# Prologue and last two pairs of a transformer block: zeros on TensorE, another order of modulation, folds and first projections, and output scaling moved to VectorE

## Chip, cores and metric

The kernel runs on one core of a Trainium2 chip. The metric is the time of one execution on the device, in microseconds; for the kernel before it is the median of 3 runs. One further execution was taken with the hardware profiler; all rows below are from it.

## The reference

One block with adaptive layer norm (T = 1024 tokens, D = 256, 16 heads of 128, window of 64 keys, LoRA of rank 16 on q, k, v and o; 8 experts of 176 with the best 2 taken, and one shared expert):

```python
mod = (silu(c) @ wmod).reshape(6, 1, D)
sa, ca, ga, sb, cb, gb = mod
ga, gb = sign(ga) * max(|ga|, 0.25), sign(gb) * max(|gb|, 0.25)
h = layernorm(x) * (1 + ca) + sa
h = rmsnorm(h) * norm_w
Q, K, V = (h @ W.T + h @ A.T @ B.T / 16 for q, k, v)   # Q, K rotated
out = softmax(Q @ K.T / sqrt(128) + window_mask) @ V
x = x + ga * (h_before_rmsnorm + out @ Wo.T + out @ oA.T @ oB.T / 16)
h = layernorm(x) * (1 + cb) + sb
x = x + gb * (top-2-of-8 experts(h) + shared expert(h))
```

## The kernel before, in words

**Tiling.** Heads are worked in 8 pairs. The attention of a pair has 4 units (2 heads times 2 halves of 512 tokens), each with its own PSUM bank (banks 0 to 3, `UNIT_BANK`). Products that need all of float32's precision are made from a high and a low part of each operand, as three products (`three`, L1089). The weights of a pair get their LoRA term folded in (`fold` on VectorE, L791), then a high part from ScalarE (`hi_of_weights`, L561) and a low part from GpSimd (`lo_of_weights`, L273). The output weights are folded (`fold_wo`), multiplied by the gate (`gate_wo` on GpSimd, L281) and split too (`hi_of_wo`, L586; `lo_of_wo`, L425).

**Order.** Each engine runs its own list, in order, and an instruction that waits holds all behind it. Six pairs run in a loop (`PE_STEP`, `ACT_STEP`, `DVE_STEP`, `POOL_STEP`, L31 to L48), the last two by the lists of the tail (L53 to L78), where 0 is the second last pair and 1 the last. In a step, pair p attends while the weights, q, k and v of pair p + 1 are made. The kinds of entries: S score products of two units; M mask and maximum (VectorE); E exponentials (ScalarE); T transposes of the probabilities, and their copies; N reciprocals of the row sums; O products with the values, and on ScalarE their scaling by the reciprocals; X transposes of the outputs, and their high parts; XL the low parts (VectorE); W output projection, and on VectorE its addition to `res`. For the next pair: G and P LoRA products and their folds; Q projections of q and k (QA VectorE's two products with the rotation tables, QB GpSimd's two sums of four); V values; PG, PH, PL gate, high and low part of the output weights. Behind the last pair: ZV variance, ZR root, ZN normalising, Z transposes, ZH their copies and high parts by ScalarE (`keep_z`, `hi_of_z`), ZL low parts, U high parts of the up weights.

**Banks for the next pair.** Q, V, G and P products go round a ring of four banks (`RING_BANK`, L183; `AHEAD`, L84, is the order in the prologue). A product waits until what lay there four places before was taken (`fill_kept`).

**Prologue.** SP issues the loads (L306 to L351). TensorE makes the rows of the first modulation (L1150), the LoRA products of pair 0, transposes of h (`turn_h`), the first four projections, the other modulation products (columns for the second norm, rows for the gates; L1184 to L1193), then values, LoRA products of pair 1 and the other projections (L1194 to L1210). VectorE normalises h and takes all this up (L880 to L915), with the gates made behind two rotations (`keep_gates`, L912). GpSimd starts when all of h is normalised (L449) and does low parts, rotations, the gating of the output weights, and the first part of the residual (L449 to L480). ScalarE ends its prologue with three copies of values, the high part of the output weights and that of LoRA weights (L615 to L618). The transfer of the values to their shifted copy waits for the last copy of values (L348 to L351). Score products of the first pair wait for rotations 1 and 3 (`rotated`, L1209).

**After the tail** the feed-forward part runs over 14 chunks, twice (L1357 on); its first products wait for the low parts of z and for the last addition of the output projection (L1358, L1360).

## Time and profile before

| what | us |
|---|---|
| median of 3 runs (477.02 to 478.32) | 477.54 |
| the profiled execution | 476.65 |
| its span, first to last instruction | 474.6 |
| TensorE busy in the span | 436.9 (92%) |
| VectorE busy | 284.5 (60%) |
| ScalarE busy | 250.4 (53%) |
| GpSimd busy | 232.3 (49%) |

TensorE has the largest share, but a share is a mean over stages with different limits, so each stage is read by itself. An idle time names the instruction that ended it as the trace sees it. The granted clock is given as a share of 2.4 GHz; 0.50 is 1.2 GHz. Times are counted from the start of the span. A row of busy time by stretch has start and end, length, then busy us and number of instructions of TensorE's products, its weight loads, VectorE, ScalarE and GpSimd, then the granted clock, the DMA's share and GB/s. A row in order of time has start, duration, engine, line, operation, written and read tiles, shapes, count, and in brackets the idle time before it with what ended it.

### The profile page before, as it was taken

Reading aid. Unit: us, or ns where it says so; the run is one execution under the profiler, and the core shown is the slowest. Engines: PE = TensorE matmul, PEld = TensorE weight load, DVE = VectorE, ACT = ScalarE, POOL = GpSimd, SP = SyncE. Lnnn points to the kernel's source line nnn. Section 1 sums busy time; section 2 is a strip of 40 time slices with the busy share of each in tenths; the row PEclk is TensorE's granted clock in tenths of the full one; section 3 lists DMA queues with packets and bytes.
Section 4 is the critical chain, followed back from the end, with each engine's and each line's share of the span. In section 5 each row is a group of like instructions: output and inputs, shape, how many; then the busy total and the mean of one; then the engine's idle time right before and its main releaser. Section 6 shows DMA issues by size and latency. Waiting matters only on the chain.

```text
span 474.6 us, 10327 instructions
## 1 busy us (share of the span) xinstructions
PE 436.9 (92%) x3813; PEld 383.0 (81%) x3815; DVE 284.5 (60%) x525; ACT 250.4 (53%) x691; POOL 232.3 (49%) x179
## 2 busy tenths in 40 slices
PE   3499799999999999999999997877999999999994
PEld 1388689889889888888889886767987888888884
DVE  3977746666666666566566556636666454554453
ACT  3432556466566466566466455575666545544441
POOL 0079797555555555555555526201245565555541
PEclk9589979999999999999999999997999999999999
DMA  8820330510510510520520310061023333333311
GB/s 243 311 69 29 90 118 2 142 67 1 137 67 0 134 71 0 127 77 0 122 83 0 84 40 0 3 180 48 1 78 95 101 115 109 94 108 93 101 55 45
DMA packets 17336, 38.45 MB, mean 81 GB/s; under 512 B 2400, under 2 KB 8672, under 8 KB 16864
## 3 DMA queue, kind: packets, MB, share of 16 engines
q1 hardware_dynamic: 17168, 38.13, 27.4%
q8 instruction: 15, 0.25, 0.2%
q14 instruction: 9, 0.07, 0.0%
q10 hardware_dynamic: 144, 0.00, 0.0%
HBM read 29.21 MB, written 1.05 MB: 64 GB/s over the span
## 4 chain that ended last, share of the span: by engine, by line
PE 71%; DVE 12%; POOL 6%; ACT 5%; issue 4%; DMA 1%; SPq 0%; DVEq 0%; ACTq 0%; POOLq 0%
PE bank L1096 45%; PE bank L1352 7%; PE bank L1272 6%; PE bank L1244 6%; PE bank L1255 3%; DVE o_lo L954 2%; PE bank L1284 1%; ACT probs L664 1%; PE bank L1337 1%; POOL w_lo L276 1%; PE bank L1114 1%; DVE small L764 1%; DMA x_sb<-in_x 1%; DVE rot_a L818 1%; DVE rot_b L816 1%
## 5 line engine op out<-in xcount | busy, mean ns | idle before, releaser
L1096 PE MATMUL bank<-hi_t,w_hi 128*128 128x512 f32 x240 | 97.5, 406 | 3.0 <-issue 3.0
L1096 PE MATMUL bank<-lo_t,w_hi 128*128 128x512 f32 x240 | 95.2, 397 | 0.0
L1096 PE MATMUL bank<-hi_t,w_lo 128*128 128x512 f32 x240 | 94.6, 394 | 0.0
L506 POOL TENSOR_TENSOR w_lo<-w_raw,w_hi 128x640 fp32r<-128x640 f32 x28 | 44.2, 1579 | 65.4 <-ACT w_hi L644 65.3
L664 ACT ACTIVATE probs<-probs,neg_max 128x128 f32<-128x128 f32 x128 | 49.5, 391 | 30.5 <-DVE neg_max L945 30.5
L1096 PEld LDWEIGHTS bank<-hi_t,w_hi 128*128 128x128 f32 x240 | 45.9, 191 | 12.0 <-issue 4.7
L276 POOL TENSOR_TENSOR w_lo<-w_raw,w_hi 128x512 fp32r<-128x512 f32 x23 | 29.7, 1290 | 52.2 <-ACT w_hi L564 25.5
L1096 PEld LDWEIGHTS bank<-hi_t,w_lo 128*128 128x128 f32 x240 | 45.7, 190 | 10.3
L1096 PEld LDWEIGHTS bank<-lo_t,w_hi 128*128 128x128 f32 x240 | 46.1, 192 | 6.7
L581 ACT ACTIVATE v_sb<-bank 128x512 f32<-128x512 f32 x32 | 18.9, 592 | 52.6 <-PE bank L1096 52.6
L1096 PE MATMUL bank<-wo_hi,o_hi 128*128 128x256 f32 x128 | 38.7, 302 | 6.5 <-DVE o_lo L954 6.5
L942 DVE TENSOR_TENSOR probs<-bank,mask_sb 128x512 f32<-128x512 f32 x32 | 22.0, 686 | 37.8 <-PE bank L1244 37.8
L678 ACT ACTIVATE o_norm<-bank,row_inv 128x128 f32<-128x128 f32 x128 | 34.7, 382 | 16.4 <-PE bank L1272 16.3
L437 POOL TENSOR_TENSOR q_t<-rot_a 128x512 f32<-128x512 f32 x16 | 20.6, 1284 | 38.6 <-DVE rot_a L818 37.4
L1096 PE MATMUL bank<-w_hi,hi_t 128*128 128x256 f32 x128 | 37.6, 294 | 0.0
L961 DVE TENSOR_TENSOR res<-bank,res 128x512 f32<-128x512 f32 x32 | 22.0, 691 | 25.3 <-PE bank L1096 25.0
L1096 PE MATMUL bank<-wo_lo,o_hi 128*128 128x256 f32 x128 | 37.2, 291 | 0.0
L988 DVE TENSOR_TENSOR rot_b<-rot_a,bank 128x512 f32<-128x512 f32 x25 | 17.2, 688 | 33.2 <-ACT rot_a L702 33.0
L1096 PE MATMUL bank<-wo_hi,o_lo 128*128 128x256 f32 x128 | 37.1, 290 | 0.0
L513 POOL TENSOR_TENSOR wo_lo<-wo_raw,wo_hi 128x256 fp32r<-128x256 f32 x28 | 25.0, 894 | 24.6 <-ACT wo_hi L698 24.4
L1096 PE MATMUL bank<-w_lo,hi_t 128*128 128x256 f32 x128 | 36.1, 282 | 0.0
L1096 PE MATMUL bank<-w_hi,lo_t 128*128 128x256 f32 x128 | 36.1, 282 | 0.0
(147 smaller groups left out, 1171.5 us busy)
## 6 DMA issues: line engine op xcount, KB each, us to landing
w_raw<-in_w_up SPq DMA_DIRECT2D x28, 320.0 KB, 2.9
w_raw<-in_w_qkv SPq DMA_DIRECT2D x8, 768.0 KB, 6.1
v_off<-v_sb SPq DMA_DIRECT2D x7, 512.0 KB, 6.0
wo_raw<-in_w_down SPq DMA_DIRECT2D x28, 128.0 KB, 2.0
lora_raw<-in_lora_pairs SPq DMA_DIRECT2D x9, 384.0 KB, 4.5
v_off<-v_sb SPq DMA_DIRECT2D x7, 448.0 KB, 4.0
wo_raw<-in_w_o SPq DMA_DIRECT2D x8, 256.0 KB, 6.0
v_off<-in_w_mod SPq DMA_DIRECT2D x2, 512.0 KB, 4.9
```

Of the source, the lines that this page charges most:

```text
L276: eng.tensor_tensor(out=w_lo[:, slot, :, cols], in0=w_raw[:, slot, :, cols], in1=w_hi[:, slot, :, cols].bitcast(f32), op=ALU.subtract) \
L437: pool.tensor_tensor(out=place(n, slot, 0), in0=rot_a[:, s, 0], in1=rot_a[:, s, 1], op=ALU.subtract).then_inc(rotated, 1)
L506: pool.tensor_tensor(out=w_lo[:, s % 2, 0, 0:UPW], in0=raw_up(s), in1=w_hi[:, s % 2, 0, 0:UPW].bitcast(f32), op=ALU.subtract) \
L513: pool.tensor_tensor(out=wo_lo[:, s % 2, 0], in0=raw_down(s), in1=wo_hi[:, s % 2, 0].bitcast(f32), op=ALU.subtract) \
L664: last = act.activation(probs[:, n % 2, b * 128:b * 128 + 128], probs[:, n % 2, b * 128:b * 128 + 128], ACT.Exp, bias=neg_max[:, n % 2, b: ...
L678: last = act.activation(o_norm[:, n % 2, b * 128:b * 128 + 128], result[:, b * 128:b * 128 + 128], ACT.Identity, scale=row_inv[:, n % 2, b ...
L942: dve.tensor_tensor(out=probs[:, n % 2], in0=UNIT_BANK[n][:, :], in1=mask_sb[:, n // 2], op=ALU.add).then_inc(masked, 1)
L961: dve.tensor_tensor(out=view, in0=UNIT_BANK[n][:, :], in1=view, op=ALU.add).then_inc(w_added, 1)
L1096: last = pe.matmul(dst, lhs(a, at), rhs(b, at), start=n == 1, stop=n == 3 * len(contraction), **more)
L1244: last = pe.matmul(UNIT_BANK[2 * n + h][64 * c:64 * c + 64, b * 128:b * 128 + 128], q_t[rows, slot, ab, q0:q0 + 64], k_t[rows, slot, ab, q ...
L1272: last = pe.matmul(result[64 * c:64 * c + 64, b * 128:b * 128 + 128], probs_t[:, n % 2, q0:q0 + 64], source[:, slot, group * 4 + b, head * ...
L1352: last = pe.matmul(dst, o_parts[a][:, slot, b * 128:b * 128 + 128], wo_parts[w][:, slot, 0], start=False, stop=True, skip_group_check=True)
```

## The change

Five things. (1) TensorE multiplies zeros (the padding of `k_t`) in three places of the prologue. (2) The other modulation products go ahead of the first projections, their loads ahead of the rotation tables, their columns into bank 3, while the last transpose of h goes to bank 2. (3) The orders of the prologue change: ScalarE's second root behind its copies of the rows; its high part of the output weights and of the LoRA weights ahead of the last two copies of values; VectorE's folds and gates ahead of rotations 4 to 7; GpSimd's gating and low part of the output weights between its last two rotations; the second group of values earlier. (4) The lists of the tail change. (5) In the last pair VectorE scales the outputs (OS), and of the first half of z VectorE makes the high parts (ZI) and ScalarE only the copies (ZK).

```diff
-PE_TAIL = [(0, "S", 0), (0, "Q", 0), (0, "Q", 1), (0, "V", 0), (0, "T", 0), (0, "Q", 2), (0, "T", 1),
-           (0, "V", 1), (0, "O", 0), (0, "O", 1), (0, "S", 1), (0, "P", 0), (0, "Q", 3), (0, "X", 0),
-           (0, "X", 1), (0, "Q", 4), (0, "Q", 5), (0, "W", 0), (0, "W", 1), (0, "T", 2), (0, "T", 3),
-           (0, "O", 2), (0, "O", 3), (1, "S", 0), (0, "Q", 6), (0, "X", 2), (0, "X", 3), (0, "Q", 7),
-           (0, "W", 2), (0, "W", 3), (0, "V", 2), (1, "T", 0), (1, "T", 1), (0, "V", 3), (1, "O", 0),
-           (1, "O", 1), (1, "S", 1), (1, "X", 0), (1, "X", 1), (1, "W", 0), (1, "W", 1), (1, "T", 2),
-           (1, "T", 3), (1, "O", 2), (1, "O", 3), (1, "X", 2), (1, "X", 3), (1, "Z", 0), (1, "Z", 1),
-           (1, "W", 2), (1, "W", 3)]
-ACT_TAIL = [(0, "A", 0), (0, "E", 0), (0, "E", 1), (0, "V", 0), (0, "T", 0), (0, "T", 1), (0, "V", 1),
-            (0, "O", 0), (0, "O", 1), (0, "X", 0), (0, "X", 1), (0, "PH", 0), (0, "E", 2), (0, "E", 3),
-            (0, "T", 2), (0, "T", 3), (0, "O", 2), (0, "O", 3), (1, "E", 0), (0, "X", 2), (0, "X", 3),
-            (1, "E", 1), (0, "V", 2), (1, "T", 0), (1, "T", 1), (0, "V", 3), (1, "O", 0), (1, "O", 1),
-            (1, "X", 0), (1, "X", 1), (1, "E", 2), (1, "E", 3), (1, "T", 2), (1, "T", 3), (1, "U", 0),
-            (1, "ZR", 0), (1, "O", 2), (1, "O", 3), (1, "X", 2), (1, "X", 3), (1, "ZH", 0),
-            (1, "ZH", 1), (1, "U", 1)]
+PE_TAIL = [(0, "S", 0), (0, "Q", 0), (0, "Q", 1), (0, "V", 0), (0, "T", 0), (0, "Q", 2),
+           (0, "T", 1), (0, "V", 1), (0, "O", 0), (0, "O", 1), (0, "S", 1), (0, "P", 0),
+           (0, "Q", 3), (0, "X", 0), (0, "X", 1), (0, "Q", 4), (0, "Q", 5), (0, "W", 0),
+           (0, "W", 1), (0, "T", 2), (0, "T", 3), (0, "Q", 6), (0, "O", 2), (0, "O", 3),
+           (1, "S", 0), (0, "X", 2), (0, "X", 3), (0, "Q", 7), (0, "W", 2), (0, "W", 3),
+           (0, "V", 2), (1, "T", 0), (1, "T", 1), (1, "S", 1), (1, "O", 0), (1, "O", 1),
+           (0, "V", 3), (1, "X", 0), (1, "X", 1), (1, "T", 2), (1, "W", 0), (1, "W", 1),
+           (1, "T", 3), (1, "O", 2), (1, "O", 3), (1, "X", 2), (1, "X", 3), (1, "Z", 0),
+           (1, "Z", 1), (1, "W", 2), (1, "W", 3)]
+ACT_TAIL = [(0, "A", 0), (0, "E", 0), (0, "E", 1), (0, "V", 0), (0, "T", 0), (0, "T", 1),
+            (0, "V", 1), (0, "O", 0), (0, "O", 1), (0, "E", 2), (0, "X", 0), (0, "X", 1),
+            (0, "E", 3), (0, "PH", 0), (0, "T", 2), (0, "T", 3), (0, "O", 2), (0, "O", 3),
+            (0, "X", 2), (0, "X", 3), (1, "E", 0), (1, "E", 1), (0, "V", 2), (1, "T", 0),
+            (1, "T", 1), (1, "E", 2), (0, "V", 3), (1, "X", 0), (1, "X", 1), (1, "T", 2),
+            (1, "E", 3), (1, "T", 3), (1, "U", 0), (1, "ZR", 0), (1, "X", 2), (1, "X", 3),
+            (1, "ZK", 0), (1, "ZK", 1), (1, "U", 1)]
 DVE_TAIL = [(0, "M", 0), (0, "M", 1), (0, "QA", 0), (0, "QA", 1), (0, "N", 0), (0, "N", 1),
-            (0, "QA", 2), (0, "M", 2), (0, "M", 3), (0, "P", 0), (0, "QA", 3), (0, "XL", 0),
-            (0, "XL", 1), (0, "QA", 4), (0, "QA", 5), (0, "N", 2), (0, "W", 0), (0, "W", 1),
-            (0, "N", 3), (1, "M", 0), (1, "M", 1), (0, "QA", 6), (0, "XL", 2), (0, "XL", 3),
+            (0, "QA", 2), (0, "M", 2), (0, "M", 3), (0, "P", 0), (0, "XL", 0), (0, "XL", 1),
+            (0, "QA", 3), (0, "QA", 4), (0, "N", 2), (0, "QA", 5), (0, "N", 3), (0, "W", 0),
+            (0, "W", 1), (0, "QA", 6), (1, "M", 0), (0, "XL", 2), (0, "XL", 3), (1, "M", 1),
             (0, "QA", 7), (0, "W", 2), (0, "W", 3), (1, "N", 0), (1, "N", 1), (1, "M", 2),
-            (1, "M", 3), (1, "XL", 0), (1, "XL", 1), (1, "W", 0), (1, "W", 1), (1, "N", 2),
-            (1, "N", 3), (1, "ZV", 0), (1, "ZN", 0), (1, "XL", 2), (1, "XL", 3), (1, "ZL", 0),
+            (1, "OS", 0), (1, "OS", 1), (1, "M", 3), (1, "XL", 0), (1, "XL", 1), (1, "N", 2),
+            (1, "W", 0), (1, "W", 1), (1, "N", 3), (1, "ZV", 0), (1, "OS", 2), (1, "OS", 3),
+            (1, "ZN", 0), (1, "XL", 2), (1, "XL", 3), (1, "ZI", 1), (1, "ZI", 0), (1, "ZL", 0),
             (1, "ZL", 1), (1, "W", 2), (1, "W", 3)]
-POOL_TAIL = [(0, "A", 0), (0, "QB", 1), (0, "QB", 3), (0, "PG", 0), (0, "PL", 0), (0, "QB", 5),
+POOL_TAIL = [(0, "A", 0), (0, "QB", 1), (0, "PG", 0), (0, "QB", 3), (0, "PL", 0), (0, "QB", 5),
              (0, "QB", 7)]
...
-AHEAD = [("G", 0), ("G", 1), ("G", 2), ("Q", 0), ("Q", 1), ("Q", 2), ("Q", 3), ("V", 0), ("P", 0),
-         ("G1", 0), ("G1", 1), ("G1", 2), ("V", 1), ("Q", 4), ("Q", 5), ("V", 2), ("Q", 6), ("Q", 7),
+AHEAD = [("G", 0), ("G", 1), ("G", 2), ("Q", 0), ("Q", 1), ("Q", 2), ("Q", 3), ("V", 0), ("V", 1),
+         ("P", 0), ("G1", 0), ("G1", 1), ("G1", 2), ("Q", 4), ("Q", 5), ("V", 2), ("Q", 6), ("Q", 7),
          ("V", 3)]
...
-        H_BANK = bank[4], bank[2], bank[0], bank[3]
+        H_BANK = bank[4], bank[2], bank[0], bank[2]
...
             sp.dma_start(nw_sb, norm_w).then_inc(ld_norm, 16)
+            sp.dma_start(wm_sb[:, :, 3 * D:5 * D], w_mod[:, :, 3 * D:5 * D]).then_inc(ld_mod_b, 16)
+            for at in (2 * D, 5 * D):
+                sp.dma_start(wm_sb[:, :, at:at + D], w_mod[:, :, at:at + D]).then_inc(ld_mod_c, 16)
             for dst, src in ((cos_sb[:, :], cos_t), (sin_sb[:, :], sin_t)):
...
-            rotate(ahead("Q", 5), 5, 0)
-            rotate(ahead("Q", 7), 7, 0)
             pool.wait_ge(mod_kept, 4)
             gate_wo(pool, ahead("P", 0), 1, 0)
+            rotate(ahead("Q", 5), 5, 0)
             lo_of_wo(1, 0)
+            rotate(ahead("Q", 7), 7, 0)
...
+            sd_before(0)
             act.wait_ge(mod_ready, 1)
...
+            sd_before(1)
...
             keep_values(ahead("V", 0), 0, 0)
+            keep_values(ahead("V", 1), 1, 0)
             for m in range(3):
                 hi_of_weights(ahead("G1", m), 1, m)
-            for n in range(1, 4):
-                keep_values(ahead("V", n), n, 0)
             hi_of_wo(1, 0)
-            split_lora_hi(2, FILLS_AHEAD)
+            split_lora_hi(2, ahead("G1", 2)[4])
+            keep_values(ahead("V", 2), 2, 0)
+            keep_values(ahead("V", 3), 3, 0)
...
-            dve.wait_ge(mod_ready, 2)
...
             fold_wo(ahead("P", 0), 16, 0)
             for m in range(3):
                 fold(ahead("G1", m), 16, 1, m)
+            dve.wait_ge(mod_ready, 2)
...
+            keep_gates()
             turn(ahead("Q", 4), 2, 4)
             turn(ahead("Q", 5), 2, 5)
-            keep_gates()
...
+                    if kind == "OS":
+                        dve.wait_ge(o_ready, unit + 1)
+                        dve.wait_ge(summed, unit + 1)
+                        dve.tensor_tensor(
+                            out=o_norm[:, n % 2].rearrange("p (b d) -> p b d", b=4),
+                            in0=UNIT_BANK[n][:, :].rearrange("p (b d) -> p b d", b=4),
+                            in1=row_inv[:, n % 2].rearrange("p (b o) -> p b o", o=1)
+                            .broadcast_to([128, 4, 128]), op=ALU.mult).then_inc(o_kept, 1)
+                    if kind == "ZI":
...
+                        dve.tensor_scalar(out=hi_t[:, n, 0:512], in0=FILL_BANK[n][:, :],
+                                          scalar1=mod_c[:, 1, n:n + 1], scalar2=mod_c[:, 0, n:n + 1],
+                                          op0=ALU.mult, op1=ALU.add).then_inc(z_hi, 1)
...
+            def keep_clock(n):
+                for _ in range(n):
+                    pe.matmul(bank[1][0:WIN, 0:WIN], k_t[:, 0, 0, 0:WIN], k_t[:, 0, 1, 0:WIN],
+                              start=True, stop=True)
+
+            pe.wait_ge(zeroed, 1)
+            keep_clock(22)
             pe.wait_ge(ld_mod_a, 16)
             pe.wait_ge(c_spread, 1)
             modulation(bank[0][:, :], 0, 512).then_inc(mod_ready, 1)
+            keep_clock(20)
...
                 last.then_inc(filled, 1)
+            keep_clock(14)
             pe.wait_ge(ld_id, 16)
...
             turn_h(0)
             turn_h(1)
+            pe.wait_ge(ld_mod_b, 16)
...
+            last.then_inc(mod_ready, 1)
+            pe.wait_ge(ld_mod_c, 32)
+            modulation(bank[1][:, 0:D], 2 * D, D)
+            modulation(bank[1][:, D:2 * D], 5 * D, D).then_inc(mod_ready, 1)
             pe.wait_ge(w_lo_done, 1)
             pe.wait_ge(h_lo, 2)
             project(ahead("Q", 0), 0, 0)
...
             values(ahead("V", 0), 0, 0)
+            values(ahead("V", 1), 0, 1)
             pe.wait_ge(all_lo, 1)
```

## Rows read from the trace of the kernel before

**Rows 1.** busy time of each engine in two stretches (start and end, length, busy us)
```profile
89.70:125.50 35.80, 35.53 (x377) 31.66 (x376) 23.32 (x40) 21.66 (x67) 18.94 (x15) 1.00 0.25 70
268.70:336.20 67.50, 57.33 (x652) 51.34 (x652) 37.88 (x73) 37.96 (x125) 16.31 (x14) 0.95 0.20 58
```

**Rows 2.** chain of waits, first pair into second (start, us, what)
```profile
74.11 4.38 PE bank L1096 x36
...
89.77 1.91 PE bank L1244 x64
...
125.57 1.91 PE bank L1244 x64
```

**Rows 3.** TensorE in order of time, prologue (start, us, line, operation, idle before)
```profile
5.42 3.78 PE L1105 MATMUL bank<-v_off,v_sb 128*128 128x512 f32 x4 [5.42 <-DMA v_off<-in_w_mod]
...
18.91 1.94 PE L1169 MATMUL bank<-id_sb,q_t 128*128 128x128 f32 x8 [3.09 <-DVE q_t L851]
23.80 0.77 PE L1096 MATMUL bank<-hi_t,w_hi 128*128 128x512 f32 x1 [2.95 <-issue]
...
33.38 1.97 PE L1105 MATMUL bank<-v_off,v_sb 128*128 128x256 f32 x8
...
47.86 1.98 PE L1244 MATMUL bank<-k_t,q_t 64*64 64x128 f32 x64
```

**Rows 4.** TensorE's waits in the last two pairs (total us, times, longest)
```profile
PE bank L1096 <- DVE o_lo L954: 4.9, 3, 3.1
```

**Rows 5.** busy time and granted clock (PEclk) in three stretches of the tail
```profile
291.60:295.00 3.40, 0.84 (x7) 0.60 (x7) 1.54 (x4) 3.40 (x18) 3.09 (x3) 1.00 0.00 0
320.60:324.00 3.40, 3.40 (x19) 3.40 (x18) 0.83 (x2) 0.00 (x0) 0.00 (x0) 0.52 0.15 51
330.60:334.00 3.40, 3.40 (x18) 3.28 (x17) 2.07 (x3) 2.92 (x5) 0.00 (x0) 0.51 0.00 0
```

**Rows 6.** GpSimd in order of time, prologue and first pair
```profile
26.56 2.65 POOL L276 TENSOR_TENSOR w_lo<-w_raw,w_hi 128x512 fp32r<-128x512 f32 x2 [25.51 <-DVE q_t L851]
...
31.77 2.35 POOL L444 TENSOR_TENSOR lora_p<-lora_raw,lora_p 32x1024 fp32r<-32x1024 f32 x1
...
49.61 1.29 POOL L437 TENSOR_TENSOR k_t<-rot_a 128x512 f32<-128x512 f32 x1 [3.03 <-DVE rot_a L818]
...
54.21 1.29 POOL L427 TENSOR_TENSOR wo_lo<-wo_raw,wo_hi 128x512 fp32r<-128x512 f32 x1 [0.81 <-ACT wo_hi L588]
...
67.53 1.30 POOL L437 TENSOR_TENSOR q_t<-rot_a 128x512 f32<-128x512 f32 x1
```

**Rows 7.** ScalarE in order of time, prologue
```profile
53.44 0.63 ACT L588 ACTIVATE wo_hi<-wo_raw 128x512 fp32r<-128x512 f32 x1 [4.88 <-POOL wo_raw L284]
```

**Rows 8.** VectorE in order of time, prologue and first pair
```profile
11.70 1.67 DVE L826 SCALAR_TENSOR_TENSOR res<-x_sb,small,v_sb 128x256 f32<-128x256 f32 x4 [0.82 <-ACT v_sb L559]
...
72.53 1.28 DVE L954 TENSOR_TENSOR o_lo<-bank,o_hi 128x512 fp32r<-128x512 f32 x2
```

**Rows 9.** DMA issues of the first 75 us (KB each, median us to landing)
```profile
sin_sb<-in_sin_t SPq DMA_DIRECT2D x1, 512.0 KB, 10.2
```

**Rows 10.** VectorE in order of time, last pair
```profile
315.22 0.69 DVE L942 TENSOR_TENSOR probs<-bank,mask_sb 128x512 f32<-128x512 f32 x1 [6.70 <-PE bank L1244]
...
326.44 1.34 DVE L770 TENSOR_SCALAR small<-small 128x4 f32<-128x4 f32 x1
...
336.21 0.69 DVE L961 TENSOR_TENSOR res<-bank,res 128x512 f32<-128x512 f32 x1 [0.42 <-PE bank L1096]
```

**Rows 11.** TensorE in order of time, last pair
```profile
319.29 0.36 PE L1096 MATMUL bank<-wo_hi,o_hi 128*128 128x256 f32 x1 [3.08 <-DVE o_lo L954]
```

**Rows 12.** ScalarE in order of time, second last pair
```profile
291.06 0.63 ACT L588 ACTIVATE wo_hi<-wo_raw 128x512 fp32r<-128x512 f32 x1 [5.07 <-POOL wo_raw L284]
```

**Rows 13.** chain of waits, second last pair (values, then output products of two units)
```profile
277.37 1.43 PE bank L1096 x12
278.80 1.90 PE bank L1272 x32
```

41 lines of the change are left out of this document (19 added, 22 removed).

## Prediction

> **What bounds the kernel now.** I read busy time by stretch first, then the chain of waits, then each engine's instructions in order of time. In the middle TensorE is never free: from one pair's first score products to the next pair's is 35.80 us (89.77 to 125.57), and it is busy for 35.53 us of that [rows 1, 2]. The change leaves that loop alone, so it can gain only ahead of it and behind it. The first pair's scores start at 47.86 and the second's at 89.77, 41.91 us later [rows 2, 3]: 6.1 us more than a step of the loop takes, lost on the way in. The way out is the last two pairs: from 268.7 to 336.2 TensorE is busy for 57.33 of 67.50 us [rows 1], so 10.2 us are waits, the largest share of it (4.9) for the low part of the outputs from VectorE [rows 4]. Two stretches of 3.4 us there have a granted clock of 0.52 and 0.51, that is 1.2 in place of 2.4 GHz [rows 5]; at half speed they hold half the work, so both together cost 3.4 us. An order without waits could win 13.6 us in the tail.
>
> **GpSimd sets the prologue.** Its queue starts at 26.56, when VectorE has normalised h, and runs on until the loop's first rotation at 67.53 with two breaks: 3.03 us for the last rotation's products from VectorE and 0.81 us for ScalarE's high part of the output weights [rows 6]. ScalarE in turn stood 4.88 us behind GpSimd's gating of those weights [rows 7], and the first exponentials, for which TensorE waits, stand behind that in its queue.
>
> **The prologue, part by part.**
> - ScalarE copies the modulation rows ahead of its second root. VectorE waited 0.82 us for these copies [rows 8]. Now only its own reciprocal (0.1) is ahead: it goes on at 10.98 in place of 11.70, and all that follows, GpSimd's start with it, is 0.72 us earlier: 25.84.
> - Zeros on TensorE: 22, 20 and 14 products of 64x64. No row shows one. Below it lie the score products of this shape, 64 records in 1.98 us, so 0.06 for the two records of a product, with several side by side; above it two transposes of 128 columns at half the clock, 0.24 us each (8 in 1.94) [rows 3], so 0.49. I take half of that, as the columns are half: 0.24. The first 22, begun at 1.1 us, end at 6.4 (2.4 to 11.9). The first modulation behind them took 3.78 us, where as many columns later took 1.97, so it ran at half the clock [rows 3]. It ends at 8.4 if the zeros raise the clock, at 10.2 if not, and its copies (0.7) are done by 10.9. Cost and gain are nothing, VectorE's statistics being the cover until 10.8. Where that cover is gone, at 0.49 each, the copies end at 14.6 and the 34 other zeros push the transposes of h by another 0.7: 4.3 us lost.
> - The other modulation products (1.97 us for the rows, and about as much for the columns ahead of them) go ahead of the first projections, into the 2.95 us ahead of 23.80 in which TensorE waits for VectorE [rows 3]. SP issues their weights' loads in the queue's place of the rotation tables, which landed 10.2 us after issue, at 16.3 [rows 9]; the products come at 19.2 and end at 23.0. The tables land some 3 us later than now, 6 us before their use. At half the clock the products end near 26, which GpSimd's queue still covers.
> - VectorE puts the folds ahead of the gates, and both ahead of the second half's rotations. The folds wait for GpSimd's low part that ended at 34.12 [rows 6], now 33.4; four folds and four gate instructions at 0.69 [rows 10], 0.6 more for copies and gaps, end at 39.5. GpSimd comes to the gating at 43.0. So neither break of [rows 6] is left: gating to 44.4, a rotation to 47.0, low part to 48.3, the last rotation to 50.9, its products ready at 44.9. The queue is 0.72 + 3.03 + 0.81 = 4.56 us ahead, and the loop's first rotation starts at 63.0.
> - ScalarE's high part of the output weights goes ahead of the last two copies of values. These wait for the gating until 44.4 and are done at 47.2; the transfer of values, behind them, lands near 54. TensorE begins the pair at 44.1, has the exponentials (from 48.7) before it needs them, and its first output products at 54.9.
> - Late next: VectorE's fifth rotation step waits for the loop's first GpSimd rotation (2.5 us, to 65.5), takes 1.3 (two instructions), and the low parts behind it 1.28 [rows 8]: 68.1. Then the first output projection starts, which was at 74.11 [rows 2]. TensorE is there at 65.1 and waits 3.0 us. Behind it each engine has slack again. **Prologue: 6.0 us.**
> - After a wait of 3.08 us for the same low part, TensorE resumed at 319.29 [rows 11], and 1.3 us later the clock was at half for 3.4 us [rows 5]. So I take one such stretch here: back 1.7 us. It is not sure: from 291.6 to 295.0 TensorE was busy for 0.84 of 3.40 us, and the clock stayed at 2.4 GHz [rows 5].
>
> **The tail** (counted from its old start). ScalarE waited 5.07 us for the gating ahead of the exponentials of units 2 and 3 [rows 12]. Now GpSimd gates before its second rotation, and these exponentials stand ahead of the high part: the first projection starts at 287.9, and the last pair's first scores at 295.0. Its second scores go ahead of its output products and start at 305.0. They need the last rotation; its VectorE step is queued behind two masks and two low parts, and GpSimd ends it at 304.9: no slack. The scores end at 306.9. VectorE then has mask and maximum (1.4), the two scalings taken from ScalarE (0.69 each: no row has one; the mask is nearest, as it too reads a bank and one operand of SBUF [rows 10]; ScalarE's rows would give more), another mask and maximum, and two low parts: 6.0 us, to 313.0. TensorE has the output products (1.90), values (1.43) [rows 13] and three groups of four transposes (0.44 each, half of [rows 3]'s): a wait of 1.4. Projections and output products take it to 318.2. VectorE's variance took 1.34 us in its last instruction beside GpSimd's low part [rows 10], and meets it again. Scalings, normalising and low parts leave waits of 1.9, 0.2, 1.2 and 0.5 us. The last projection ends at 326.5, VectorE's last add at 327.6, which was at 336.9 [rows 10]. The Z copies given to VectorE (0.69 each) run beside ScalarE's other two and take nothing from TensorE. **Tail: 9.3 us** at full clock; the feed-forward part follows, unchanged.
>
> TensorE is idle for 3.8 of the 5.5 us from 318.2 on, with transposes between, and before 330.6 it was much the same [rows 5]; no row says whether transposes hold the clock. The Trainium skill (TensorE: Matmul & The Clock Gate, Part 4: PE-mode transpose) says that they don't count as busy time the way other products do; by that rule the tail falls to the half clock once more, and the time is the second rival's.
>
> **Sum.** 6.0 - 1.7 + 9.3 = 13.6 us. The profiled execution took 476.65 (span 474.60), 0.9 under the median of 477.54. The change makes it 463.0 on its own scale and **463.9** on the median's.
>
> **Rivals.**
> - No half clock in the first pair: 462.2. For it stands the stretch of 291.6, against it the 3.08 us wait. 0.17.
> - Half clock in the tail too, 1.7 more: 465.6. 0.20.
> - Zeros at their upper price, 4.3 more: 468.2. Against it, their columns are half a transpose's. 0.12.
> - The tail makes its own waits, since the last rotation has no slack and all behind it is VectorE's: 2 us left there, 4.3 in the prologue: 471.2. 0.06.
> - The orders only move the waits about, and the change doesn't do what it says: 477.5. 0.03.
> - Slower: TensorE's queue now stands still at the modulation weights ahead of the first projection. Each us of landing after 23 delays everything behind, and from 36.5 on the 13.6 are gone. At four times the tables' 10.2 us, from an issue near 7.5, it is 48.3: 489. Against it, the tables landed in that same place by 16.3 [rows 9]. 0.03.
>
> **How the numbers follow.** The forecast has 0.39. From 459.5 to 470.0 lie the first four cases, 0.88; the lower end leaves 2.7 us for zeros that cost their lower price and waits that I counted twice, the upper end is wider because an order on paper errs towards too early. About 0.3% (1.4 us) is what a measurement of this kernel can tell from no change: faster 0.94, same 0.03, slower 0.03.
>
> **What would show it.** Right: first scores near 44, GpSimd without a break from 25.8 to 63, the first output projection near 68 behind a wait of 3 us, a tail of 58 us with some 5 us of waits. Wrong: TensorE waiting for modulation weights; a first modulation that ends after 10.5; the last pair's second scores waiting over 1 us for GpSimd; a step of the loop that isn't 35.8.

## The result and the profile after

The changed kernel takes **464.48 us** (median of 4 runs, 463.76 to 466.93) where the kernel before, beside it, takes 477.37: a ratio of 0.9737, 95% interval 0.9718 to 0.9756. The profiled execution took 464.87, its span is 463.1 (before 476.65 and 474.6). TensorE is now busy for 95% of the span.

The prologue first: TensorE in order of time (start, duration, line, operation, idle before), then busy time and granted clock (PEclk) of stretches of it.

```profile
1.10 4.06 PE L1176 MATMUL bank<-k_t 128*64 128x64 f32 x44 [1.10 <-POOL k_t L424]
5.31 1.98 PE L1129 MATMUL bank<-v_off,v_sb 128*128 128x512 f32 x4
7.22 2.55 PE L1176 MATMUL bank<-k_t 128*64 128x64 f32 x40
...
18.95 1.84 PE L1214 MATMUL bank<-small,v_off 128*128 128x1 f32 x16
20.66 3.42 PE L1129 MATMUL bank<-v_off,v_sb 128*128 128x256 f32 x8
23.51 0.99 PE L1120 MATMUL bank<-hi_t,w_hi 128*128 128x512 f32 x1
...
44.67 1.98 PE L1280 MATMUL bank<-k_t,q_t 64*64 64x128 f32 x64
...
68.68 0.43 PE L1120 MATMUL bank<-wo_hi,o_hi 128*128 128x256 f32 x1 [2.88 <-DVE o_lo L963]
```

```profile
14.40:17.30 2.90, 2.90 (x26) 2.53 (x25) 2.87 (x10) 2.26 (x10) 0.00 (x0) 0.50 1.07 380
17.30:21.00 3.70, 3.54 (x33) 3.41 (x32) 3.38 (x9) 0.89 (x3) 0.00 (x0) 0.96 1.04 333
21.00:24.50 3.50, 3.50 (x10) 2.79 (x9) 2.35 (x6) 2.86 (x12) 0.00 (x0) 0.51 0.94 320
68.90:72.10 3.20, 3.20 (x16) 3.20 (x16) 2.02 (x4) 0.92 (x2) 2.40 (x3) 0.50 0.00 0
```

The first modulation takes 1.98 us where it took 3.78 [rows 3]: the zeros raise the clock for it. They do not hold it. The granted clock is 0.50 from 14.4 to 17.3 and 0.51 from 21.0 to 24.5, so the modulation's rows take 3.42 in place of 1.97. The first scores are at 44.67 (47.86 before), the first output projection at 68.68 (74.11) behind a wait of 2.88 us, and then comes the half clock (1.2 GHz, a granted clock of 0.50): the 36 products that took 4.38 [rows 2] take 6.05.

The kernel before had a half clock in its first pair too, and a longer one: TensorE waited 2.53 us for the exponentials, and the clock was 0.51 from 57.8 to 64.6.

```profile
58.13 1.11 PE L1255 MATMUL bank<-id_sb,probs 128*128 128x128 f32 x4 [2.53 <-ACT probs L664]
...
57.80:64.60 6.80, 6.05 (x26) 4.61 (x28) 0.86 (x4) 3.50 (x14) 6.64 (x4) 0.51 0.57 212
```

After, TensorE doesn't wait there, and the clock is 1.00 from 46 to 68. So the change removed one such stretch and put a shorter one behind the low parts; of the two, the prediction's sum names only the second.

The chain of waits shows both, the second pair's scores 3.79 earlier than before, and an unchanged step of 35.81:

```profile
68.68 6.05 PE bank L1120 x36
...
85.98 1.91 PE bank L1280 x64
...
121.79 1.91 PE bank L1280 x64
```

GpSimd's queue runs without a break to the loop's first rotation, 4.04 us earlier than in [rows 6]:

```profile
43.56 1.30 POOL L286 TENSOR_TENSOR wo_raw<-wo_raw,mod_b 128x512 f32<-128x512 f32 x1
44.94 1.28 POOL L439 TENSOR_TENSOR q_t<-rot_a 128x512 f32<-128x512 f32 x1
...
63.49 1.29 POOL L439 TENSOR_TENSOR q_t<-rot_a 128x512 f32<-128x512 f32 x1
```

The tail, as TensorE's waits from the second last pair on (total us, times, longest), then VectorE, and then the clock near its end:

```profile
PE bank L1120 <- DVE o_lo L963: 1.6, 2, 1.3
PE bank L1257 <- DVE q_t L788: 1.3, 1, 1.3
PE bank L1320 <- DVE o_norm L985: 1.1, 1, 1.1
```

```profile
315.14 0.17 DVE L778 TENSOR_SCALAR small<-small 128x4 f32<-128x4 f32 x1
315.22 1.29 DVE L985 TENSOR_TENSOR o_norm<-bank,row_inv 128x512 f32<-128x512 f32 x2
316.88 0.18 DVE L783 RECIPROCAL small<-small 128x4 f32<-128x4 f32 x1 [0.37 <-ACT small L630]
...
323.32 1.28 DVE L970 TENSOR_TENSOR res<-bank,res 128x512 f32<-128x512 f32 x2
```

```profile
314.00:318.00 4.00, 2.11 (x24) 1.45 (x20) 3.52 (x14) 3.23 (x5) 1.53 (x1) 1.00 0.61 223
318.00:322.00 4.00, 3.46 (x19) 3.47 (x20) 3.13 (x6) 1.39 (x2) 0.00 (x0) 0.58 0.24 82
```

In the tail the low parts of the outputs cost 1.6 us of waiting where they cost 4.9 [rows 4]. VectorE's last add ends at 324.60 (336.90, [rows 10]). From VectorE's first mask of the second last pair to that end the tail now takes 57.60 us, where it took 66.14: 8.54 less. One stretch at half the clock is left in it.

Where the 11.5 us of the two spans are: 3.76 ahead of the tail (that first mask starts at 267.00, before 270.76), 8.54 in it, and 0.8 given back behind it (138.5 us from the last add to the end, before 137.7), in a further stretch at half the clock near 336, at code that the change leaves alone.

### The profile page after: what moved, and what is told of

The parts are those of the page before. It is cut to its first block, busy times and chain, and to the rows that moved or that the text cites. A ratio compares the mean times of both kernels' runs of the same rounds, so it can differ in the third digit from the quotient of the medians.

```text
span 463.1 us, 10545 instructions
## 1 busy us (share of the span) xinstructions
PE 441.3 (95%) x3925; PEld 389.4 (84%) x3927; DVE 287.2 (62%) x531; ACT 244.6 (53%) x673; POOL 233.2 (50%) x179
## 4 chain that ended last, share of the span: by engine, by line
PE 76%; DVE 9%; POOL 6%; ACT 3%; DMA 2%; issue 2%; SPq 0%; DVEq 0%; ACTq 0%; POOLq 0%
PE bank L1120 48%; PE bank L1388 8%; PE bank L1280 6%; PE bank L1308 6%; PE bank L1291 3%; DVE o_lo L963 2%; DMA w_raw<-in_w_up 1%; PE bank L1373 1%; PE bank L1138 1%; DMA x_sb<-in_x 1%; PE bank L1320 1%; POOL res L478 1%; POOL w_lo L278 1%; DVE rot_b L824 1%; DVE small L772 1%
## 5 line engine op out<-in xcount | busy, mean ns | idle before, releaser
L684 ACT ACTIVATE o_norm<-bank,row_inv 128x128 f32<-128x128 f32 x112 | 30.5, 384 | 17.2 <-PE bank L1308 17.2
L824 DVE SCALAR_TENSOR_TENSOR rot_a<-bank,cos_sb 128x512 f32<-128x512 f32 x32 | 22.0, 688 | 23.9 <-POOL q_t L441 14.2
```

The lines of the kernel that those rows point to most:

```text
L684: last = act.activation(o_norm[:, n % 2, b * 128:b * 128 + 128], result[:, b * 128:b * 128 + 128], ACT.Identity, scale=row_inv[:, n % 2, b ...
L824: dve.scalar_tensor_tensor(out=by_cos, in0=of[0], scalar=scale, in1=cos_sb[:, half:half + 512], op0=ALU.mult, op1=ALU.mult)
```

## The experiments

My theory after this reading: the parts add up; the zeros and the modulation's place are covered; what is left in the prologue hangs on the queues of GpSimd and VectorE ahead of the first output projection; the scaling by VectorE is needed in the tail. All runs are shown together, times beside the kernel before at 477.4 to 477.5. "First scores" is the start of TensorE's first score products, "pair 2" the start of VectorE's first mask of the second pair, "tail" runs from that mask of the second last pair to VectorE's last add, both from the profiled execution alone.

| kernel | median (range), us | ratio, 95% interval | first scores | pair 2 | tail |
|---|---|---|---|---|---|
| before | 477.37 (477.02 to 478.32) | 1 | 47.86 | 91.71 | 66.14 |
| after | 464.48 (463.76 to 466.93) | 0.9718 to 0.9756 | 44.67 | 87.92 | 57.60 |
| no_zeros | 465.0 (463.4 to 468.8) | 0.9717 to 0.9776 | 47.53 | 87.34 | 59.46 |
| prologue_alone | 474.85 (471.87 to 475.92) | 0.9911 to 0.9958 | 44.85 | 88.09 | 67.49 |
| tail_alone | 469.35 (467.53 to 471.39) | 0.9801 to 0.9834 | 49.65 | 93.90 | 58.08 |
| rotations_first | 465.76 (465.0 to 469.02) | 0.9746 to 0.9799 | 44.87 | 90.40 | 56.81 |
| xl_first | 460.8 (460.33 to 461.67) | 0.9631 to 0.9664 | 44.85 | 85.39 | 56.86 |
| res_vector | 463.63 (463.34 to 466.23) | 0.9701 to 0.9746 | 44.73 | 86.94 | 57.78 |
| scale_scalar | 467.77 (466.23 to 469.05) | 0.9767 to 0.9810 | 46.15 | 88.05 | 59.88 |
| busy_tail | 465.3 (464.33 to 465.98) | 0.9718 to 0.9756 | 44.98 | 89.35 | 56.60 |
| xl_no_zeros | 462.9 (461.82 to 464.04) | 0.9671 to 0.9698 | 48.67 | 86.79 | 58.32 |
| xl_busy | 461.95 (459.97 to 462.61) | 0.9643 to 0.9685 | 44.85 | 84.66 | 56.72 |
| xl_busy_loads | 462.27 (460.3 to 463.23) | 0.9650 to 0.9690 | 48.52 | 87.18 | 56.92 |
| modulation_late | 467.7 (465.69 to 470.24) | 0.9774 to 0.9823 | 49.16 | 88.92 | 57.84 |

Runs of one kernel lie up to 5.4 us apart, all those of the kernel before 2.3 (476.9 to 479.2). The profiled executions show one reason: the same instructions get half-clock stretches in some executions and not in others. Read together, the 14 profiled executions show it in three places.

- First pair, from 43 us to the second pair. In seven executions TensorE had a wait of 2.4 us or more there (2.44 to 2.97 for the low parts in after, prologue_alone, scale_scalar and busy_tail, 2.53 and 2.54 for the exponentials in before and tail_alone, 5.26 in rotations_first), and each was followed by half the clock. In the other seven no wait was over 1.81, and the clock stayed at 1.00.
- Tail in the new order. Without a half-clock stretch it took 56.6 to 56.9 us (five executions), with one 57.6 or more (seven).
- From the last add to the end. It took 137.7 us without such a stretch (before, rotations_first, res_vector), 138.5 with one (eight executions), 140.1 or 140.2 with one twice as long (no_zeros, xl_busy, modulation_late), though no edit is meant to change this part.

So one trace can differ from another by a few us that the edit didn't make, and each time below is read together with its trace.

**prologue_alone and tail_alone.** The change in two halves.

To after, for prologue_alone, with the four tail lists of before:

```diff
-                    if kind == "ZK":
+                    if kind == "ZH":
...
-                    if kind == "OS":
...
-                    if kind == "ZI":
```

To before, for tail_alone, the same lines the other way, with the four tail lists of after.

> The kernel after with the tail of before (its lists for the last two pairs, outputs and Z scaled by ScalarE as before). My theory: the two parts add up, and the prologue is worth the 3.8 us by which the tail began earlier in the trace of after: 473.6. Rival: the prologue is worth the 6.0 us of the forecast and the half clock's 1.7 is not a part of it (471.4). Second rival: the tail's order needs the earlier start, and the prologue alone gives under 2 us (475.5 or more).

> The kernel before with the new tail alone (new lists for the last two pairs, outputs scaled by VectorE, Z's high parts on VectorE). My theory: 8.5 us shorter from the first scores of the last pair but one to VectorE's last add, so 468.9, with the same waits as in the tail of after: 1.3 us ahead of the last pair's first output projection and 1.1 and 1.3 around the transposes. Rival: a part of the tail's gain comes from the loop handing over earlier, and the tail alone gives 7 or less (470.4 or more).

The tail alone gives 8.1 us (469.35) and 8.06 in its trace, near the 8.5 expected. Its waits are not those expected: behind the 1.3 us ahead of the first output projection there is one of 2.4 ahead of the last output transposes and none for z, as VectorE's variance fell beside GpSimd's low part (1.45 us for its last instruction; 0.17 in after). Its prologue is that of the kernel before, and still its second pair began 2.19 later (93.90), so by this much two executions of one prologue can differ. The prologue alone gives 2.6 by the medians, between my theory and the second rival; by its ratio 2.0 to 4.2, which holds the 3.8. Its trace has the 3.6 us ahead of the tail (91.71 to 88.09), and then the old tail took 1.35 more than in the kernel before. The gains by ratio, 0.65% and 1.83%, sum to 2.48%, against 2.63% of the whole: within the intervals they add up. By the medians alone it is 2.6 and 8.1 us against 12.9.

**no_zeros.** What the 56 products are worth.

```diff
-            keep_clock(22)
...
-            keep_clock(20)
...
-            keep_clock(14)
```

> The kernel after without its 56 products of zeros. My theory: they raise the clock for the first modulation only (1.98 us where it was 3.78), and VectorE's statistics cover that, since its scaling of h can't start before 10.8 either way; so the time stays within 0.5 us of 464.5, the first scores within 0.3 us of 44.67, and GpSimd's queue begins within 0.2 us of 25.70. Rival: the products keep TensorE's clock up until the first projections; without them the modulation's rows and the first projections run later and the time grows by 1.5 to 3 us, to 466 to 467.5.

The time is the expected one, the steps are not. TensorE of this run in order of time:

```profile
4.88 3.78 PE L1129 MATMUL bank<-v_off,v_sb 128*128 128x512 f32 x4 [4.88 <-DMA v_off<-in_w_mod]
...
17.73 1.94 PE L1193 MATMUL bank<-id_sb,q_t 128*128 128x128 f32 x8 [0.80 <-DVE q_t L859]
19.46 3.41 PE L1203 MATMUL bank<-small,v_off 128*128 128x1 f32 x16
22.73 3.76 PE L1129 MATMUL bank<-v_off,v_sb 128*128 128x256 f32 x8
25.93 0.99 PE L1120 MATMUL bank<-hi_t,w_hi 128*128 128x512 f32 x1
```

All of it is at half speed, and the first scores come 2.86 us later, not within 0.3. VectorE scales h at 10.52 all the same, so the first modulation is covered as the prediction says; the later modulation is not. But the wait ahead of the first output projection shrinks to 1.8 us, no half clock follows (4.55 for the 36 products), and the second pair begins 0.58 earlier than in after. In these two traces the zeros win 2.86 us, and the wait and the half clock behind it take them back. That the zeros bring the first scores forward is seen in more than one trace: of the nine executions with them and with the order of after, seven have the first scores at 44.7 to 45.0, one at 46.15 and one at 48.52; the two without have them at 47.53 and 48.67. This execution took 467.77, 2.8 over its kernel's median, with half-clock stretches twice as long as after's in the tail and behind it.

**rotations_first.** GpSimd's order ahead of the loop undone.

```diff
+            rotate(ahead("Q", 5), 5, 0)
+            rotate(ahead("Q", 7), 7, 0)
             pool.wait_ge(mod_kept, 4)
             gate_wo(pool, ahead("P", 0), 1, 0)
-            rotate(ahead("Q", 5), 5, 0)
             lo_of_wo(1, 0)
-            rotate(ahead("Q", 7), 7, 0)
```

> The kernel after with GpSimd's two last rotations put back ahead of its gating of the output weights. Theory A (GpSimd's queue sets the start of the first output projection, whatever ScalarE does): the gating comes at 48.7, the break of 0.8 us for ScalarE's high part is back, the loop's first rotation starts at 64.3 in place of 63.5, and the time is 465.3. Theory B (ScalarE's place in the chain sets it): its exponentials wait behind the gating, start 3 to 4 us later than 48.9, TensorE stands 2.5 to 3 us more at the transposes of the probabilities, and the time is 467.0 to 468.

The mechanism is theory B's, the time theory A's. TensorE's longest wait in the first pair is now

```profile
PE bank L1120 <- ACT v_sb L586: 5.3, 1, 5.3
```

behind ScalarE's last copies of values, which stand behind its wait for the gating; the first exponentials start at 53.96, 5.1 later. A half clock comes there (0.50 from 51.0 to 56.8). But TensorE then arrives at the first output projection without a wait, its 36 products take 4.38, and the second pair is 2.48 us late. The profiled tail and what follows it had no half clock (56.81 and 137.7), so the two profiled executions differ by less, 0.9, and the medians by 1.3, with overlapping intervals. In this trace the order of after is worth 2.5 us at the second pair; in the time it is not clear of noise, and the wait in part only changes its place.

**xl_first.** The place of the low parts in VectorE's loop order.

```diff
-            ("QA", 3), ("M", 2), ("M", 3), ("P", 0), ("QA", 4), ("XL", 0), ("XL", 1), ("G", 1),
+            ("QA", 3), ("M", 2), ("M", 3), ("P", 0), ("XL", 0), ("XL", 1), ("QA", 4), ("G", 1),
```

> The kernel after with VectorE's two low parts put ahead of its fifth rotation step in the loop's order (as the new tail does). Theory: the first pair's low parts no longer stand behind GpSimd's first rotation; they start when ScalarE's high parts are done (66.0 in the trace of after) and the first output projection starts near 66.8 in place of 68.68, behind a wait of 1.0 us that is followed by no half clock: 1.9 and 1.7 us less, 461.0. If the half clock comes all the same: 462.6. Rival: in the steady loop the fifth rotation, now 1.3 us later, makes TensorE wait in each pair, a step grows over 35.8, and the time is 464.5 or more.

460.8, 3.7 us under after: this beats both kernels, and its interval and after's are apart. Its chain has no half clock behind the first output projection, and a step of 35.73:

```profile
67.66 4.54 PE bank L1120 x36
...
83.45 1.91 PE bank L1280 x64
...
119.18 1.91 PE bank L1280 x64
```

The projection starts 1.0 us earlier, not 1.9 (66.8 was expected), as ScalarE's high parts came later too: VectorE waited 0.69 for them. The rest of the 2.5 us at the second pair is the 6.05 that is now 4.54. Five steps of the loop give 0.4, and 0.74 come from the tail, which in this execution had no half clock, with the transposes and waits of after:

```profile
314.00:318.00 4.00, 2.44 (x20) 1.97 (x19) 3.88 (x9) 2.09 (x5) 0.22 (x1) 1.00 0.29 88
318.00:322.00 4.00, 4.00 (x28) 3.62 (x27) 3.93 (x9) 1.12 (x2) 1.91 (x1) 1.00 0.00 0
```

**res_vector.** The queue of GpSimd shortened.

```diff
-                pool.tensor_tensor(out=view, in0=view, in1=per_column(mod_b, 0, 4),
-                                   op=ALU.mult).then_inc(res_done, 1)
...
+                dve.tensor_tensor(out=view, in0=view, in1=per_column(mod_b, 0, 4),
+                                  op=ALU.mult).then_inc(res_done, 1)
```

> The kernel after with the two products of the residual with the gates moved from GpSimd to VectorE, behind its last rotation step of the prologue. Theory (GpSimd's queue sets the first output projection): its queue is 4.8 us shorter, the loop's first rotation starts at 58.7, VectorE's fifth rotation step doesn't wait (1.2 us), the projection starts at 67.5 behind a wait of 1.7 us, and as the wait of 1.8 us in the run without zeros was followed by no half clock, none comes here: 1.2 and 1.7 us less, 461.6. With a half clock 463.3. Rival: VectorE's first masks, 1.1 us later, make TensorE wait at the first transposes of the probabilities, and the time is 464.5 or more.

0.85 faster than after by the medians, with overlapping intervals: inconclusive in time. GpSimd's rotation came 2.94 us earlier (60.55), not 4.8, and VectorE's first masks 2.83 later (49.52), because

```profile
45.17 4.43 DVE L923 TENSOR_TENSOR res<-res,mod_b 128x1024 f32<-128x1024 f32 x2
```

takes 2.2 us a product, and GpSimd beside it takes longer too:

```profile
44.99 1.28 POOL L439 TENSOR_TENSOR q_t<-rot_a 128x512 f32<-128x512 f32 x1
46.24 2.27 POOL L441 TENSOR_TENSOR q_t<-rot_b 128x512 f32<-128x512 f32 x1
```

The projection started at 69.21, later than in after, and the second pair still 0.98 earlier, since the wait was 1.5 us and no half clock followed it. As VectorE was late as well, this run doesn't tell alone how far GpSimd's queue set the projection.

**scale_scalar.** Outputs of the last pair scaled by ScalarE again.

```diff
 ACT_TAIL:
-            (1, "T", 1), (1, "E", 2), (0, "V", 3), (1, "X", 0), (1, "X", 1), (1, "T", 2),
-            (1, "E", 3), (1, "T", 3), (1, "U", 0), (1, "ZR", 0), (1, "X", 2), (1, "X", 3),
+            (1, "T", 1), (1, "O", 0), (1, "O", 1), (1, "E", 2), (0, "V", 3), (1, "X", 0), (1, "X", 1), (1, "T", 2),
+            (1, "E", 3), (1, "T", 3), (1, "U", 0), (1, "ZR", 0), (1, "O", 2), (1, "O", 3), (1, "X", 2), (1, "X", 3),
...
 DVE_TAIL:
-            (1, "OS", 0), (1, "OS", 1), (1, "M", 3), (1, "XL", 0), (1, "XL", 1), (1, "N", 2),
-            (1, "W", 0), (1, "W", 1), (1, "N", 3), (1, "ZV", 0), (1, "OS", 2), (1, "OS", 3),
+            (1, "M", 3), (1, "XL", 0), (1, "XL", 1), (1, "N", 2),
+            (1, "W", 0), (1, "W", 1), (1, "N", 3), (1, "ZV", 0),
```

> The kernel after with the last pair's four outputs scaled by ScalarE again (before its exponentials of unit 2, and behind its last root), the rest of the new order kept. Theory: ScalarE's scaling takes 2.2 us for two units where VectorE's takes 1.28, and stands in the way of the exponentials and high parts: the last pair's first output projection is 1.5 to 2 us later and the last transposes 2 us later, 468 in all. Rival: ScalarE has the room (it is busy for half of the span), and the time is within 0.7 of 464.5: the new order alone carries the tail's gain.

467.77, as the theory has it; the tail is 2.28 us longer, with one half-clock stretch in both. TensorE's waits in the last pair:

```profile
PE bank L1320 <- ACT o_norm L684: 3.2, 1, 3.2
PE bank L1120 <- DVE o_lo L963: 1.7, 1, 1.7
```

The second unit pair costs most: ScalarE's scaling (2.16 us for two units) stands behind its wait for the feed-forward weights and its table load. The last pair's first projection is 1.1 us later in the tail (a wait of 1.7 against 1.3), where 1.5 to 2 were expected.

**busy_tail** and **xl_busy.** Is it the idle time that lets the clock fall? The edit fills two waits of the tail with products of the identity; xl_busy has the edit of xl_first besides.

```diff
-           (1, "T", 3), (1, "O", 2), (1, "O", 3), (1, "X", 2), (1, "X", 3), (1, "Z", 0),
-           (1, "Z", 1), (1, "W", 2), (1, "W", 3)]
+           (1, "T", 3), (1, "O", 2), (1, "O", 3), (1, "K", 5), (1, "X", 2), (1, "X", 3), (1, "K", 5), (1, "Z", 0),
+            (1, "Z", 1), (1, "W", 2), (1, "W", 3)]
...
+                    if kind == "K":
+                        for _ in range(n):
+                            pe.matmul(bank[5][:, 0:128], id_sb[:, :], id_sb[:, :], start=True,
+                                      stop=True)
```

> The kernel after with five products of 128x128 (the identity by itself, into a bank that is free) in each of TensorE's two last waits of the tail, ahead of the last output transposes and ahead of those of z. Theory A (the clock follows how busy TensorE is): the granted clock stays at 1.00 from 316 to 322, the eight transposes of z take 1.0 us in place of 1.97, and VectorE's last add ends 0.5 to 0.9 us earlier: 463.6 to 464.0. Theory B (this stretch falls to half the clock whatever fills the waits): the clock is 0.5 for some of 316 to 322 as before, and the time is 464.5.

> The low parts ahead of the fifth rotation step, and the ten filling products in the tail's last two waits. Theory: the tail was 1.0 us shorter with them and its clock at 1.00, but a longer half-clock stretch behind the first pair's wait hid it in that run; with that wait gone it shows: 459.8. Rival: another half-clock stretch comes later, as the one near 336, and the time stays at 460.8.

In busy_tail the clock stays at 1.00 and the tail is 1.0 us shorter, as theory A says:

```profile
314.00:318.00 4.00, 4.00 (x50) 3.48 (x48) 3.88 (x13) 2.66 (x4) 1.21 (x1) 1.00 0.91 318
318.00:322.00 4.00, 3.83 (x31) 3.40 (x31) 3.77 (x9) 2.25 (x5) 0.33 (x1) 1.00 0.29 93
```

The time does not show it (465.3): in this execution the half clock of the first pair was longer, the second pair began 1.43 later, and the clock fell near 334 as it did in after near 336. In xl_busy the tail is 56.72 against 56.86 of xl_first, which had no half clock there either, and the time is no better: the rival. That filled waits keep the clock up is not shown, as the same stretch stayed at 1.00 without them in xl_first and rotations_first. It is a hint that the three executions with these products (the third is xl_busy_loads) all kept 1.00 there, and of the nine with the new tail and without them seven did not.

**xl_no_zeros.** The zeros again, once the first pair's wait is short; the two edits of xl_first and no_zeros together.

> The low parts ahead of the fifth rotation step, and the products of zeros left out. Theory: without zeros the first scores start 2.9 us later (as in the run without zeros alone); there the wait for the low parts and the half clock behind it took that up. Now only a wait of 1.2 us is left ahead of the first output projection, so 1.7 of the 2.9 us reach the end: 462.5. Rival: the zeros are worth nothing here either, and the time stays within 0.5 of 460.8.

462.9, 2.1 over xl_first and with an interval apart from its, near what the theory has. The size is less sure: xl_busy and xl_busy_loads, which have the zeros and were measured beside this run, took 461.95 and 462.27, with overlapping intervals. TensorE hardly waits ahead of the first output projection now (under 0.3 us), so 1.4 us of the later first scores arrive at the second pair (86.79 against 85.39). The rest is in this execution's tail, where VectorE's variance fell beside GpSimd (1.43 us for its last instruction), TensorE waited 2.4 and half the clock followed; the zeros are not shown to do that.

**xl_busy_loads.** SyncE's order: to xl_busy, the loads ahead of the last transfer of values and no longer behind the loop.

```diff
-SP_TAIL = [(0, "VA", 1), (0, "VB", 3)]
+SP_TAIL = [(0, "VA", 1), (0, "UL", 0), (0, "VB", 3)]
...
+                if "UL" in kinds:
+                    sp.wait_ge(w_lo_done, 3 * PAIRS)
+                    sp.wait_ge(wo_lo_done, PAIRS)
+                    for s in range(4):
+                        load_up(s, s)
+                        load_down(s, s)
...
-            sp.wait_ge(w_lo_done, 3 * PAIRS)
-            sp.wait_ge(wo_lo_done, PAIRS)
-            for s in range(4):
-                load_up(s, s)
-                load_down(s, s)
```

> As the kernel with low parts first and filling products, and SyncE issues the eight loads of the feed-forward weights ahead of the last transfer of values in place of behind it. Theory: ScalarE no longer waits 1.0 us for the first of them, its last root is ready before VectorE has scaled the outputs, and VectorE's 0.2 to 0.4 us of waiting goes: 459.5. Rival: the loads hold up the values' transfer, the last output products wait for it, and the time is 461.5 or more.

The time is the rival's (462.27), its cause is not there, and the theory's gain isn't either. The loads issue at 288 in place of 305, ScalarE doesn't wait for them, and VectorE's wait for the root is gone; but GpSimd's low part of these weights now falls beside VectorE's variance, whose last instruction takes 0.79 in place of 0.17. The tail is as long as without it:

```profile
314.02 0.79 DVE L778 TENSOR_SCALAR small<-small 128x4 f32<-128x4 f32 x1
314.73 1.27 DVE L985 TENSOR_TENSOR o_norm<-bank,row_inv 128x512 f32<-128x512 f32 x2
315.93 0.16 DVE L783 RECIPROCAL small<-small 128x4 f32<-128x4 f32 x1
```

This execution shows something else. Its prologue is the code of xl_busy, and VectorE and ScalarE run alike to within 0.2 us up to 24.5; but the modulation's products ran at half the clock (3.41 and 3.76 us, in xl_busy 2.14 and 1.97), the first projection started at 26.39 (23.71), the first scores 3.67 us later, and the second pair 2.52. TensorE had stood idle for 1.13 us ahead of the transposes of h there, and not at all in xl_busy.

**modulation_late.** TensorE's later modulation products put back behind the first projections.

```diff
             project(ahead("Q", 2), 0, 2)
             project(ahead("Q", 3), 0, 3)
+            pe.wait_ge(ld_mod_b, 16)
+            for j in range(2 * KD):
...
+            modulation(bank[1][:, D:2 * D], 5 * D, D).then_inc(mod_ready, 1)
```

> The kernel after with TensorE's later modulation products back behind the first four projections (the loads, the folds and gates and all other queues stay as in after). Theory (GpSimd's queue and VectorE's order set the first output projection, TensorE has room ahead of it): they run at full clock there, 3 us in place of 5.3; the first projection starts at 23.1, the first scores about 2.5 us later than 44.67, and the time stays within 0.7 of 464.5. Rival: what TensorE does later ahead of the first scores is later in the end, and the time is 466.5 to 467.5.

467.7, with an interval apart from that of after: the rival's time, and my theory fell. The trace shows only a part of the reason. The products do run at full clock (1.84 and 1.97), the first projection is no earlier for it (24.16; 23.51 in after), the folds and gates of VectorE are late, GpSimd's rotation waits again (1.13), and the loop's first one comes at 65.98, 2.49 later. But this execution was late before it came to the edit: VectorE's first statistics, which wait for x, began 0.48 later, the LoRA products and the first transposes of h ran at half the clock (5.06 and 1.97 us; in after 3.08 and 1.06), and GpSimd started 1.37 later (27.07). The second pair begins just 1.00 later, and 1.7 of the 2.9 us between the two spans lie behind the last add, in a half-clock stretch twice as long. That TensorE had no room to give there is thus argued, not shown.

## Why the prediction held, and where it did not

- **Sum.** 463.9 against 464.48 on the medians, a gain of 12.9 for 13.6 forecast; on the profile's own scale 464.87 against 463.0. Of its terms, prologue less half clock was 4.3 and came to 3.8; the tail was 9.3 and came to 8.5 in the profiled execution; the feed-forward part "unchanged" lost 0.8, as the profiled execution of before was one of the three without a half clock there. All three were forecast too large, and it is luck that the medians lie closer than the profiles.
- **Copies ahead of the second root.** h is scaled at 10.84 (10.98 expected).
- **Zeros.** 0.18 us each for the first 22 (0.23 in xl_first, 4.96 for all), 0.13 at full clock, under the 0.24 taken; the rival with their upper price fell. "Cost and gain are nothing" is true of the time of after (no_zeros is within its interval), but for another reason than the cover named: 2.9 us of gain at the first scores end in a wait. Once that wait is gone they are worth 1.4 at the second pair, and 2.1 by the medians of xl_no_zeros and xl_first.
- **Modulation first.** The products started at 18.95 (19.2) and ended at 23.5 to 24, since the clock fell at 21.0. The sentence that failed is "at half the clock the products end near 26, which GpSimd's queue still covers": in xl_busy_loads and no_zeros they ended there, the first scores came 2.9 to 3.7 us later, and of that 2.5 reached the second pair where no longer wait hid it.
- **GpSimd without a break, low parts late next.** 43.56, 44.94, 63.49 and 68.68 against 43.0, 44.4, 63.0 and 68.1, with a wait of 2.88 against 3.0: the chain was as worked out. What it rested on was VectorE's order, as xl_first showed; the prediction named that queue without taking it for the lever.
- **Half clock behind the wait.** 1.67 against 1.7. The two longer waits ([rows 11] and this one, 3.08 and 2.88 us) were followed by it, and so were those of 2.44 to 2.97 ahead of the same projection in prologue_alone, scale_scalar and busy_tail (6.03 to 7.20 for the 36 products); the ones of 0.7 to 1.8 in six other runs were not (4.54 or 4.55). The first rival, no half clock there, came only with a shorter wait.
- **The tail.** Counted from its start, the last pair's scores at 26.27 and 36.32 (26.26 and 36.26), the low parts' end at 44.28 (44.3), a wait of 1.28 (1.4). The scalings cost 0.65 each (0.69). Of the waits of 1.9, 0.2, 1.2 and 0.5 behind that, two of 1.1 and 1.3 are there. In after the variance did not meet GpSimd (0.17, not 1.34), because GpSimd had to wait for ScalarE, and that for a load that SyncE issued behind the transfer of the last values. That path was not in the prediction; it cost VectorE 0.37. It is a matter of tenths: in no_zeros, tail_alone and xl_no_zeros the two met (1.27 to 1.45), and TensorE waited 2.2 to 2.4 for the scaled outputs.
- **Clock of the tail.** It fell in after (0.58 from 318 to 322), as the second rival has it, and stayed up in xl_first. Between the two tails lie 0.74 us, not 1.7; VectorE's last two adds wait for nothing in either, so TensorE's loss doesn't reach the end whole; at full clock the tail is 9.28 shorter than before, the 9.3 forecast. The Trainium skill (TensorE: Matmul & The Clock Gate, Part 4: PE-mode transpose) says that transposes don't count as busy time the way other products do. Around the same transposes, with the same waits of 1.1 and of 1.3 to 1.5 us, three executions fell to half the clock (after, res_vector, modulation_late) and two did not (xl_first, rotations_first), so the measurement leaves this undecided.

What stays open: which executions get a half-clock stretch ahead of the first scores, in the tail behind its shorter waits, and near 336. It moves single runs by 1 to 4 us, and no edit here settled it. Not tried singly were ScalarE's second root behind its copies, VectorE's folds and gates ahead of the rotations, and the high parts of z on VectorE.

## What to carry to other kernels

Look past the wait to the order of the queue whose instruction ended it: two low parts that stood behind a step waiting for another engine cost 2.5 us by the second pair, undone by swapping entries of a list. An edit that proves worthless next to such a wait is to be tried again once it is gone. Where half the clock follows a wait, as in the first pair here, the wait's price is both together, so a shorter wait can be worth more than the difference in length. And one profiled execution doesn't show how often such a stretch comes: put several side by side before a difference is put down to an edit.

## What the runs showed of the hardware

- VectorE beside GpSimd, both operands in SBUF: the gates' last step took 1.67 us (0.69 for the same shape with an operand in a bank; while GpSimd was idle, such steps of half the width took 0.42 each, four in the 1.67 at 10.84), and in res_vector both sides lost some 0.8 to 1 us an instruction (2.2 on VectorE, where two of 0.69 would be 1.4; 2.27 in place of 1.28 on GpSimd). The Trainium skill (SBUF — State Buffer, SBUF: two separate sides) says that an operation of VectorE with two SBUF inputs and one of GpSimd that reads SBUF hold their shared ports by turns, each for a whole instruction; these rows agree.
- In after TensorE was busy for 3.54 of the 3.70 us from 17.3 to 21.0, with the last zeros, transposes and products of one column, at a granted clock of 0.96; from 21.0 to 24.5 it was 0.51.
- In the first pair each wait of 2.4 to 5.3 us was followed by half the clock (seven executions of seven), and in the seven without a wait over 1.81 us the clock stayed at 1.00. Against it stands the stretch from 291.6 to 295.0 in before, with 0.84 us of work in 3.40 and a clock of 1.00 [rows 5].
- The granted clock of no_zeros reads 1.00 from the start to 317 us, while its products up to 27 took the times of half speed (3.78 for the first modulation, 1.98 in after): there durations tell the clock.
